# The run-out of the first attention written out by hand, with the first two turns of the channel mix inside it

### What is the reference?

```python
# x: (8 batches, 512 tokens, 128 channels), all in float32
x = x + LN(attn0(LN(x)))      # 16 heads of 64, causal, no scale but sqrt(64) on the logits
x = x + LN(mix(LN(x)))        # channel mix, below
x = x + LN(attn1(LN(x)))      # 16 heads of 8, alibi, causal
x = x + LN(experts(LN(x)))    # 8 routed experts, 2 taken, and a shared one

# attn0: key_weights = softmax(causal(Q K^T * 8)), and then
o = einsum('bhmm,bhmv->bhmv', key_weights, V)   # only the DIAGONAL of the weights is used
y = einsum('bhmv,hdv->bmd', o, P_o)

# mix
xr = mu_r * x + (1 - mu_r) * x_prev             # x_prev: the token before
xk = mu_k * x + (1 - mu_k) * x_prev
out = sigmoid(xr @ W_r.T) * (relu(xk @ W_k.T) ** 2 @ W_v.T)
```

### What was edited?

- The attention's turns end with turn 7. The steps of turns 8 and 9 are written out on each engine, and turns 0 and 1 of the channel mix are called among them; its loop then starts at turn 2.
- The spreads of batch 7 go to the two banks of `score_ps` in turns, and the output product of pair n - 1 follows the spread of pair n.
- The mean and variance of batch 0 for the channel mix are taken before the last diagonal sum of batch 7, and its normalisation follows the weights of batch 7; TensorE turns it before it turns the weights.
- The preparations of weights (`scale_queries`, `now_and_last`) stand ahead of the multiplications of batch 7; the splits of the second attention's weights move from the mix's turns 0 and 1 to its turns 2 and 3.
- The mix's buffers (`xt_pad`, `k_relu`, `k_act`, `gate`, `gated`) lie over `w0_hi` and `w0_lo`.

```diff
+        def last_spread(n):
+            return score_ps[:, n % 2]
...
-            for b in range(B - 1, B + 2):
-                turn(b)
+            turn(B - 1)
...
         def ffn_turns(turn):
-            for b in range(B + 2):
+            for b in range(2, B + 2):
                 turn(b)
# GpSimd
             turns(pool, attention_turn)
+            rstds(1, 0, "ln", var, rstd)
...
+            rstds(0, B - 2, "pn", pvar, prstd)
...
+            ffn_turn(0)
+            ffn_turn(1)
+            rstds(0, B - 1, "pn", pvar, prstd)
             ffn_turns(ffn_turn)
# ScalarE
+            attention_step(B - 2, "yt", 0)
+            act.wait_ge(s["pool_const"], setup_level("pool_const", 2, 0))
+            ffn_turn(0)
+            attention_step(B - 1, "turn_w", 0)
+            attention_step(B - 2, "y_copy", 0)
+            attention_step(B - 1, "yt", 0)
+            ffn_turn(1)
+            attention_step(B - 1, "y_copy", 0)
             ffn_turns(ffn_turn)
# VectorE, end of an attention turn
+                if b == B - 1:
+                    pre_stats(1, 0)
                 diagonal(PAIRS - 1)
...
-            for b in range(B + 2):
+            for b in range(B):
                 attention_turn(b)
+            pre_norm(1, 0)
+            scale_queries()
             v.tensor_scalar(one_minus_mu[:], mu[:], -1.0, 1.0, ALU.mult, ALU.add).then_inc(s["dve_const"], 1)
...
+            dve.wait_ge(s["vw_used"], level("vw_used", 0, B - 2, PAIRS))
+            for n in range(PAIRS):
+                if n == 2:
+                    attention_step(B - 2, "post_stats", 0)
+                elif n == 4:
+                    attention_step(B - 2, "post_add", 0)
+                elif n == 5:
+                    ffn_turn(0)
+                dve.wait_ge(s["spread"], level("spread", 0, B - 1, n + 1))
+                weigh(n, last_spread(n))
+            ffn_turn(1)
+            attention_step(B - 1, "post_stats", 0)
+            attention_step(B - 1, "post_add", 0)
             ffn_turns(ffn_turn)
# TensorE
+            wait_read(B - 1, "v", PAIRS - 1)
+            project_out(B - 2)
+            pe.wait_ge(s["unit_max"], level("unit_max", 0, B - 1, 2 * UNITS))
+            ffn_turn(0)
+            wait_read(B - 1, "k", PAIRS - 1)
+            attention_step(B - 1, "turn_w", 0)
+            attention_step(B - 2, "turn_y", 0)
+            pe.wait_ge(s["wgt_rows_ok"], level("wgt_rows_ok", 0, B - 1, 1))
+            for n in range(PAIRS):
+                if n >= 2:
+                    pe.wait_ge(s["vw_ok"], level("vw_ok", 0, B - 1, n - 1))
+                mm(last_spread(n), pair_rows_r[:, n], wgt_rows[:], start=True, stop=True).then_inc(s["spread"], 1)
+                if n == 1:
+                    wait_read(B - 2, "turn_y", 0)
+                if n >= 1:
+                    project_pair(B - 1, n - 1)
+            project_pair(B - 1, PAIRS - 1)
             pe.wait_ge(s["dve_const"], setup_level("dve_const", 1, 5))
+            ffn_turn(1)
+            attention_step(B - 1, "turn_y", 0)
+            wait_read(B - 1, "turn_y", 0)
             ffn_turns(ffn_turn)
```

More of the change, by code:

```diff
@@ L158, in build @@
             wgt_rows = sb("wgt_rows", [2 * H, T], F32R)
+            with ExitStack() as over_w0:
+                sb_over = scope(over_w0)
+                xt_pad = sb_over("xt_pad", [P, 2, T + 1])
+                k_relu = sb_over("k_relu", [P, 2, T])
+                k_act = sb_over("k_act", [P, 2, T])
+                gate = sb_over("gate", [P, 2, NT, P])
+                gated = sb_over("gated", [P, 2, NT, P])
             w0_hi = sb("w0_hi", [P, 3, H * DK], F32R)
@@ L174, in build @@
             diag_parts = sb("diag_parts", [P, 2, NT, 2, P // 2])
[L175 to L181, removed]
         with ExitStack() as stack:
@@ L640, in attention_turn @@
             def attention_turn(b):
-                if isinstance(b, int) and b == B + 1:
-                    rstds(1, 0, "ln", var, rstd)
                 steps = plan(b, act=True)
@@ L652, in _ @@
             turns(pool, attention_turn)
+            rstds(1, 0, "ln", var, rstd)
+            pool.wait_ge(s["proj_v"], level("proj_v", 0, B - 1, PAIRS))
+            pool.wait_ge(s["proj"], level("proj", 0, B - 1, 2 * PAIRS))
             nc.gpsimd.memset(xt_pad[:, :, 0:1], 0.0).then_inc(s["pool_const"], 1)
+            rstds(0, B - 2, "pn", pvar, prstd)
             def ffn_turn(b):
@@ L665, in ffn_turn @@
                     rstds(1, b + 1, "ln", var, rstd)
-                if b == 0:
+                if b == 2:
                     nc.gpsimd.memset(va[:], 0.0).then_inc(s["pool_const"], 1)
-                elif b == 1:
+                elif b == 3:
                     pool.wait_ge(s["pool_const"], setup_level("pool_const", 2, 1))
@@ L771, in _ @@
             turns(act, attention_turn)
-            act.wait_ge(s["pool_const"], 3)
             def ffn_turn(b):
@@ L1010, in residual, with weigh @@
                 post_add(stage, b, y)
+            def weigh(n, weights):
+                v.tensor_tensor(vw[:, n], vt[:, n], weights, ALU.mult).then_inc(s["vw_ok"], 1)
             def attention_step(b, step, n):
@@ L1023, in attention_step @@
                         dve.wait_ge(s["vw_used"], level("vw_used", 0, b, 0))
-                    v.tensor_tensor(vw[:, n], vt[:, n], bank[:], ALU.mult).then_inc(s["vw_ok"], 1)
+                    weigh(n, bank[:])
                 elif step == "pre_stats":
@@ L1040, in diagonal @@
                     v.tensor_reduce(diag[:, :, 2 * c:2 * c + 2], diag_parts[:, c % 2], AX_X, ALU.add).then_inc(s["diag_ok"], 1)
[L1042 to L1046, removed]
                 steps = plan(b)
@@ L1063, in attention_turn @@
                             diagonal(c - 1)
-                if not scored(b):
-                    return
+                if b == B - 1:
+                    pre_stats(1, 0)
                 diagonal(PAIRS - 1)
@@ L1105, in _ @@
                                     ALU.mult).then_inc(s["dve_const"], 1)
-            dve.wait_ge(s["res_ok"], setup_level("res_ok", 1, 0))
             def ffn_turn(b):
@@ L1329, in attention_step, with project_pair @@
                     turn_xn(0, b)
+            def project_pair(b, n):
+                pe.wait_ge(s["vw_ok"], level("vw_ok", 0, b, n + 1))
+                mm(side_ps[:], po_turned[:, n], vw[:, n], start=n == 0, stop=n == PAIRS - 1,
+                   skip_group_check=True).then_inc(s["vw_used"], 1)
             def project_out(b):
                 for n in range(PAIRS):
-                    pe.wait_ge(s["vw_ok"], level("vw_ok", 0, b, n + 1))
-                    mm(side_ps[:], po_turned[:, n], vw[:, n], start=n == 0, stop=n == PAIRS - 1,
-                       skip_group_check=True).then_inc(s["vw_used"], 1)
+                    project_pair(b, n)
             def wait_read(b, step, n):
@@ L1346, in attention_turn @@
                 steps = plan(b)
[L1348 to L1353, removed]
+                last = {0: ("q", 0, 0), 1: ("k", 0, 0)}
                 def take(index, step):
@@ L1412, in _ @@
             NOW, LAST = range(2)
-            pe.wait_ge(s["unit_exp"], level("unit_exp", 0, B - 1, 2 * UNITS))
             def ffn_turn(b):
```

### What does the profiler show before the change?

How to read it: one execution, slowest core, us unless ns; L and a number is a source line. 1 busy time by engine, 2 the same in 40 slices (tenths; PEclk the granted TensorE clock), 3 DMA queues, 4 the chain that set the end, 5 groups by cost and what they waited for, 6 DMA issues and landing times.

```text
span 1609.3 us, 32104 instructions
## 1 busy us (share of the span) xinstructions
PE 1419.0 (88%) x10666; PEld 847.8 (53%) x10666; DVE 1055.5 (66%) x3037; ACT 869.0 (54%) x1995; POOL 563.5 (35%) x738
## 2 busy tenths in 40 slices
PE   5888899989999576899998999899977999999997
PEld 3444444444444254555555555555545777777775
DVE  4886877977878487655656546565426676767665
ACT  5776767767768131254545444454445554555553
POOL 2765655656557142000000000000002465555555
PEclk9999999998999687587878767787678999999999
DMA  7100000000000000000000000000001000000000
GB/s 146 22 4 1 1 1 0 0 0 0 0 0 1 0 20 1 2 3 3 2 3 3 3 3 2 3 3 3 3 2 51 1 7 7 7 0 7 7 7 13
DMA packets 40265, 13.81 MB, mean 9 GB/s; under 512 B 23440, under 2 KB 39836, under 8 KB 40148
## 3 DMA queue, kind: packets, MB, share of 16 engines
q1 hardware_dynamic: 40148, 12.27, 3.4%
HBM read 9.64 MB, written 2.10 MB: 7 GB/s over the span
## 4 chain that ended last, share of the span: by engine, by line
PE 44%; issue 23%; POOL 15%; DVE 13%; ACT 3%; SPq 1%; POOLq 1%; DMA 1%; ACTq 0%; DVEq 0%
POOL act_lo L691 7%; PE proj_ps L1487 6%; POOL on_diag L632 5%; PE proj_ps L1293 5%; PE unit_ps L1530 4%; PE unit_ps L1526 3%; PE proj_ps L1295 3%; PE proj_ps L1294 3%; PE proj_ps L1335 3%; PE unit_ps L1384 2%; DVE negmax L1174 2%; POOL diag_parts L637 2%; PE score_ps L1530 2%; DVE qa L1138 1%; DVE probs L1057 1%
## 5 line engine op out<-in xcount | busy, mean ns | idle before, releaser
L751 ACT ACTIVATE probs<-probs,negmax 128x128 f32<-128x128 f32 (+3 forms) x512 | 282.4, 554 | 74.5 <-DVE negmax L1057 74.2
L632 POOL TENSOR_TENSOR on_diag<-probs,ident 128x256 f32<-128x256 f32 x256 | 188.9, 738 | 173.8 <-ACT probs L751 172.0
L1174 DVE TENSOR_REDUCE negmax<-unit_ps 128x2 f32<-128x768 f32 (+3 forms) x160 | 132.3, 848 | 140.6 <-PE unit_ps L1530 140.6
L691 POOL TENSOR_TENSOR act_lo<-act_s,act_hi 128x512 fp32r<-128x512 f32 x128 | 164.1, 1289 | 143.8 <-ACT act_hi L886 143.5
L853 ACT ACTIVATE pt<-unit_ps 128x256 f32<-128x256 f32 (+1 forms) x192 | 114.4, 632 | 138.0 <-PE unit_ps L1530 135.3
L1057 DVE CUSTOM_DVE_ANT_0 probs<-unit_ps,mask_row 128x128 f32<-128x128 f32 (+3 forms) x352 | 154.3, 485 | 35.0 <-PE unit_ps L1384 30.1
L1384 PE MATMUL unit_ps<-k_all,q_all 64*128 64x128 f32 (+3 forms) x704 | 140.3, 492 | 18.7 <-DVE k_all L1019 12.1
L615 POOL TENSOR_TENSOR prstd<-pvar,power 128x4 f32<-128x4 f32 x32 | 32.3, 1009 | 334.5 <-DVE pvar L936 334.5
L1526 PE MATMUL unit_ps<-sub_bf 32*128 32x96 bf16 (+3 forms) x2816 | 116.3, 221 | 36.4 <-DVE qa L1138 26.4
L1246 DVE TENSOR_TENSOR act_f<-silu,unit_ps 128x512 f32<-128x512 f32 x144 | 97.4, 685 | 72.1 <-ACT silu L902 67.4
L902 ACT ACTIVATE silu<-unit_ps 128x512 f32<-128x512 f32 x144 | 85.2, 597 | 108.7 <-PE unit_ps L1295 100.6
(11 more groups left out here) (227 smaller groups left out, 3215.1 us busy)
## 6 DMA issues: line engine op xcount, KB each, us to landing
x<-in_L_attn_x SPq DMA_DIRECT2D x8, 256.0 KB, 4.5
out<-x SPq DMA_DIRECT2D x8, 256.0 KB, 2.3
qa<-negmax_rows SPq DMA_DIRECT2D x64, 8.0 KB
w_raw<-in_L_attn_P_q SPq DMA_DIRECT2D x1, 512.0 KB, 5.0
w_raw<-in_L_attn_P_k SPq DMA_DIRECT2D x1, 512.0 KB, 6.9
w_raw<-in_L_attn_P_v SPq DMA_DIRECT2D x1, 512.0 KB, 7.5
po_raw<-in_L_attn_P_o SPq DMA_DIRECT2D x1, 512.0 KB, 4.3
e_raw<-in_L_ffn_Wg SPq DMA_DIRECT2D x4, 128.0 KB, 2.3
```

The lines of the kernel that those rows point to most:

```text
L632: nc.gpsimd.tensor_tensor(on_diag[:, u % 2], probs[:, u % NP, :, P * t:P * (t + 1)], ident[:].unsqueeze(1).broadcast_to([P, 2, P]), ALU.mu ...
L691: nc.gpsimd.tensor_tensor(act_lo[:, n % NA, i], (act_s if n else act_f)[:, i], act_hi[:, n % NA, i].bitcast(F32), ALU.subtract).then_inc(s ...
L751: nc.scalar.activation(probs[:, u % NP, i, 0:w], probs[:, u % NP, i, 0:w], ACT.Exp, bias=negmax[:, t, 2 * c + i:2 * c + i + 1], scale=-1.0 ...
L1174: v.tensor_reduce(negmax[:, t, GH * g + 2 * pair:GH * g + 2 * pair + 2], fill_ps(2 * (SLOTS * g + u))[:, :, at:at + P * (t + 1)], AX_X, AL ...
```

### How long did it take before?

| what | us |
|---|---|
| median of three runs | 1603.97 |
| the profiled execution's own time | 1611.14 |
| its span in the trace | 1609.3 |
| TensorE busy (share of the span) | 1419.0 (88%) |
| VectorE busy | 1055.5 (66%) |
| ScalarE busy | 869.0 (54%) |
| GpSimd busy | 563.5 (35%) |

### What was predicted before the run?

One 47.7 us chain from batch 7's weights to the mix's third turn, TensorE idle half the time, was taken as the bound; third turn 20 us earlier, less 1.8 for splits, leaves 18: 1604 - 18 = 1586 us, between 1580 and 1593.

### Did it help?

Change in run time: -1.1%.

The changed kernel takes 1587.62 us (median of 6 runs, 1584.87 to 1593.85); the kernel before, run again beside it, 1606.29 us (median of 6, 1603.4 to 1607.52). The ratio is 0.9888 with a 95% interval of 0.9857 to 0.9919: about 18 us faster, 13 to 23 by the interval.

A forecast was written before the change was run, and what follows sets the result against it.

The forecast's parts named there:

- The beginning: Start of batch 7's run-out: its weights' rows come at about 531.7 us instead of 530.3, and VectorE begins to multiply at 532.4.
- TensorE needs 1.07 us a pair at full clock and 2.14 at half: Batch 7's spreads and output products: TensorE's time for one spread and one product, at either clock.
- I expect half clock for some five microseconds: Batch 7's spreads and products: TensorE at half clock for about 5 us, last product at 546 instead of 556.6 us.
- VectorE's work: Batch 7's run-out: eight multiplications, batch 6's norm and addition and one set of statistics end near 542 us.
- From the last product to the third turn: Before the mix's third turn: xn, K and R 4.7 us, turn_y 1.4, statistics 1.5, power 1.0, addition 1.8; start 556.4.
- The splits moved into turns 2 and 3 give back about 1.8 us: Channel mix, turns 2 and 3, which VectorE bounds: the splits moved there cost about 1.8 us of the gain.
- The way to the other side: Second attention: granted clock some 5% lower over about 480 us eats the gain, kernel about 1610 us; chance of slower 0.03.

### Why was the prediction right, and which of its steps were not?

The forecast was 1586 us, 18 us less, and 1587.62 us was measured. That the sum came out to 2 us is luck in part, because errors of opposite sign cancelled: up to the last product 12.1 us were gained where 10.6 were forecast, from there to the third turn of the mix 10.4 instead of 9.6, and behind it 3.8 us were given back instead of 1.8.

**Main cause.** The kernel got faster because the output products of the last batch and the first two turns of the channel mix moved into time in which TensorE idled, and because TensorE, hardly idle any more, kept its full clock: 1.00 granted from the weights of batch 7 until 552 us, where it was 0.50 from 532 to 552 us before. From those weights to the first product of the second attention 105.10 us became 86.45. Of these 18.65 us the two moves give 10.4, and the rest of the change gives 8.2.

- With both moves undone and the rest of the change kept, the stretch took 96.90 us (kernel 1600.71 us beside 1605.08 of the kernel before). The rest is thus worth 8.2 us: spreads (the matmuls that copy the weights of two heads, one ahead of each product) over two banks, norms and preparations in another order. Which of these gives how much was not tried. The two moves together are worth 10.4 us.
- They aren't worth that singly. With the mix's turns alone put behind, the stretch took 100.12 us, worse than with both undone, since the clock fell to 0.50 in a wait of 1.72 us and a pair of product and spread took 2.73 us instead of 1.48. Two matmuls of no use in that wait brought it to 91.28 us. So in keeping the clock lie at least 8.8 us of the 13.7 that the mix's turns are worth in the changed kernel. The other 4.8 (91.28 - 86.45) are overlap, and in part clock again, since with the turns behind some of their products ran at 0.50 as well (1.92 us for two K products instead of 1.02).
- With the products alone put behind the spreads the stretch took 93.72 us: 7.3 us more. Here, too, the clock had fallen to 0.50, and the products took 9.17 us where 7.13 is their time at full clock.

The Trainium skill ("TensorE: Matmul & The Clock Gate", What's actually happening) gives the array's clock two levels, 1.2 and 2.4 GHz, and says that activity releases the higher one. The trace agrees on the levels: granted clocks of 0.50 and 1.00, and two K products in 1.91 us at the one and 1.02 at the other. On the activity it agrees only in part: products and spreads in alternation, with TensorE shown as busy throughout, stayed at 0.50 for 18 us.

**The beginning was right.** The weights' rows were forecast for 531.7 us and the first multiplication for 532.4; they came at 531.93 and 532.58.

**"TensorE needs 1.07 us a pair at full clock and 2.14 at half": mis-sized.** A pair measured 1.48 us at full clock and 2.73 at half. Of the forecast's 1.07 us the product's length in a row of products (0.86 us) leaves 0.21 for the spread; in the alternation the next spread starts 1.05 us after the product, and the product 0.43 us after the spread. The few rows to a spread save nothing on its weight load: the Trainium skill's same page (LDWEIGHTS) says that a load of 32 rows takes as long as one of 128, and the trace agrees with 0.18 us beside 0.19.

**"I expect half clock for some five microseconds": did not happen.** The clock stayed at 1.00. Together with the step above, this put the last product at 544.99 us where 546 was forecast: pairs too short, clock too slow. VectorE's work was forecast to end near 542 us; its last multiplication ended at 543.82, after 1.05 us of waiting for a spread. By the forecast's own 1.07 us a pair and the full clock that occurred, the gain would have come out at 21 us.

**From the last product to the third turn** 10.4 us were forecast and 9.59 measured; xn, K and R took 3.8 us instead of 4.7, at the clock that was kept. The third turn started 22.0 us earlier, not 20.

**"The splits moved into turns 2 and 3 give back about 1.8 us": half of what was given back.** From the third turn to the second attention the kernel before took 57.44 us and the changed one 61.24: 3.8 us more. VectorE's work on the splits is 1.97 of that, measured with the splits in turns 5 and 6. The other part, 1.8 us, is mostly the clock, which the sum left out: TensorE now idles 3.7 us while batch 7 is normed, its clock falls to 0.50 within that gap, and in the third turn K, the gate and the square come late. Five matmuls of no use in the gap took 1.4 us off the way to the second attention (turn 2 from 9.55 to 8.15 us); 0.4 us of it were left, with the clock at 0.50 again in the fourth turn.

**The way to the other side**, a lower clock in the second attention, did not decide the result. In the profiled executions of the kernel before and of the changed one, that attention took 597.8 and 592.6 us, and in the six variants, with the same work there, 591.2 to 608.4 us. I take that for scatter from one execution to the next: 19 runs of the kernel before, taken together, lay between 1602.4 and 1622.57 us, with mean granted clocks of 0.884 in the shortest and 0.869 in the longest. No kernel was traced twice. Whether the change shifts its mean by a microsecond or two can't be told from these runs.

### What carries over to other kernels?

In a run-out, where engines wait for each other in turn, look at the granted clock before adding up durations: work moved between waits pays twice if it keeps TensorE's clock, and may pay less than nothing if the clock falls all the same (here, in one trace each: interleaved at half clock 100.12 us, one after the other 96.90). Undo the parts of such a change one at a time and together; here they don't add up (7.3 and 13.7 us singly, 10.4 together), and only the traces tell why. A matmul of no use in a short wait is a cheap test of whether the clock is the cause.

### What did the runs show of the hardware that was not expected?

- The clock fell after short waits. With the mix's turns behind the run-out, TensorE idled 1.72 us (529.41 to 531.13 us), after having been busy for 2.80 us of the 3.41 before (from 526 us). The window from 528 to 530 us has a clock of 1.00 and the one from 530 to 532 us 0.52, so it fell close to 530.1 us, before that wait was half over. In the changed kernel waits of up to 0.72 us at the same place left it at 1.00.
- It did not come back while spreads and products alternated. In that kernel TensorE shows as busy for 2.00 of every 2.00 us from 532 to 550 us at a clock of 0.50, and the clock rose only during the last products, which follow each other without a spread. With all products in a row (from 535.61 us) it rose between 540 and 542 us. "Busy" in the profile is thus no sign that the clock will rise; why the alternation doesn't count was not tried.
- The second attention, the same work in all kernels, took 592.6 us (changed kernel), 597.8 (before), 598.7 (mix's turns behind), 608.4 (products behind the spreads) and 591.2 (mix's turns behind, with the filler). Effects of a few microseconds must be read from the stretch that was edited.
